# A two-layer graph network: the node table split in two 4-byte parts in place of three bf16 parts, and 14 of 64 rows picked by TensorE

**Profile.** How to read it: one execution, slowest core, us unless ns; L and a number is a source line. 1 busy time by engine, 2 the same in 40 slices (tenths; PEclk the granted TensorE clock), 3 DMA queues, 4 the chain that set the end, 5 groups by cost and what they waited for, 6 DMA issues and landing times.

```text
span 3885.6 us, 43134 instructions
## 1 busy us (share of the span) xinstructions
PE 3134.9 (81%) x16282; PEld 1560.6 (40%) x16282; DVE 2421.6 (62%) x4228; ACT 214.8 (6%) x238; POOL 2919.4 (75%) x3059
## 2 busy tenths in 40 slices
PE   3799999999999999960027999999999999999600
PEld 3445555555444444530013444444444444444300
DVE  4787878787877777771426565555656555565624
ACT  1000000000000000000011010100101010010100
POOL 7777777777777777776777777777777777777767
PEclk7899999999999999985568999999999999999855
DMA  4221212121212212111113222232322223231221
GB/s 128 71 60 40 60 40 59 40 60 40 60 40 49 50 40 60 40 46 43 41 47 93 57 70 78 56 92 56 92 56 64 84 56 92 56 91 40 62 55 41
DMA packets 128947, 233.07 MB, mean 60 GB/s; under 512 B 60464, under 2 KB 110353, under 8 KB 118927
## 3 DMA queue, kind: packets, MB, share of 16 engines
q0 software_dynamic: 97344, 74.95, 12.6%
q10 hardware_dynamic: 8128, 82.24, 5.7%
q1 hardware_dynamic: 23432, 75.33, 5.5%
HBM read 142.88 MB, written 89.43 MB: 60 GB/s over the span
## 4 chain that ended last, share of the span: by engine, by line
POOL 40%; issue 13%; DMA 0%; DVE 0%; POOLq 0%; ACT 0%; DVEq 0%
POOL gath L508 35%; POOL rows_sb L575 5%; DMA rows_sb<-scan_rows,end_sb 0%; DMA scan_rows<-fix,fix_i 0%; DMA gath<-x_rows,idx 0%; DMA fix<-scan_rows,fix_i 0%; DVE scan L828 0%; DMA scan_rows<-scan 0%; DMA x_rows<-x_sb 0%; POOLq L84 0%; POOLq L553 0%; POOL fix L563 0%; DVE rows_sb L960 0%; DVE var L963 0%; DVE mean L958 0%
## 5 line engine op out<-in xcount | busy, mean ns | idle before, releaser
L649 PE MATMUL ps_c<-table,rows_sb 125*128 125x480 bf16 x14400 | 3004.8, 372 | 357.1 <-issue 189.2
L649 PEld LDWEIGHTS ps_c<-table,rows_sb 125*128 125x128 bf16 x14400 | 1420.7, 99 | 1901.3 <-issue 289.7
L508 POOL DMA_INDIRECT gath<-x_rows,idx x1421 | 1346.6, 948 | 442.2 <-issue 432.7
L508 POOL DMA_INDIRECT gath<-c_rows,idx x1379 | 1318.5, 956 | 420.2 <-issue 420.2
L877 DVE TENSOR_TENSOR rows_sb<-ps_c,mask 128x960 f32<-128x960 f32 x240 | 445.7, 1857 | 943.9 <-PE ps_c L649 938.0
L834 DVE TENSOR_TENSOR_SCAN scan<-ps_t,scan,gath 128x64 f32<-128x64 f32 (+1 forms) x2496 | 603.5, 324 | 118.6 <-ACT gath L476 78.3
L861 DVE TENSOR_TENSOR rows_sb<-ps_t,threshold 128x2560 bf16<-128x2560 int16 x240 | 357.9, 1491 | 8.3
L884 DVE TENSOR_REDUCE gath<-rows_sb 128x96 f32<-128x960 f32 x240 | 276.7, 1153 | 8.3
L575 POOL DMA_INDIRECT rows_sb<-scan_rows,end_sb x196 | 208.6, 1064 | 62.0 <-issue 59.1
L785 DVE TENSOR_TENSOR hot_lo<-ps_t,dst_lo 128x2048 bf16<-128x2048 f32 x104 | 236.6, 2275 | 0.0
L788 DVE TENSOR_TENSOR hot_hi<-ps_t,dst_hi 128x1568 bf16<-128x1568 f32 x104 | 184.8, 1777 | 0.0
(11 more groups left out here) (110 smaller groups left out, 402.3 us busy)
## 6 DMA issues: line engine op xcount, KB each, us to landing
scan_rows<-scan ACTq DMA_DIRECT2D x50, 1536.0 KB, 6.5
edge<-edge_attr SPq DMA_DIRECT2D x24, 1536.0 KB
gath<-x_rows,idx POOLq DMA_INDIRECT x1421
gath<-c_rows,idx POOLq DMA_INDIRECT x1379
srcs<-src_tenth SPq DMA_DIRECT2D x48, 320.0 KB
rows_sb<-scan_rows,end_sb POOLq DMA_INDIRECT x196, 2.4
rows_sb<-c_rows SPq DMA_DIRECT2D x1, 2343.8 KB
rows_sb<-x_rows SPq DMA_DIRECT2D x1, 2343.8 KB
```

Of the source, the lines that this page charges most:

```text
L508: pool.indirect_dma_start(gath[:, slot, t * D:(t + 1) * D], None, table, bass.IndirectOffsetOnAxis(ap=idx[:, slot, t:t + 1], axis=0),).the ...
L649: mm = pe.matmul(acc[side][:, g, :], hot_node[0:TP, side, j, g, :], table[0:TP, part, j * W_ROW:(j + 1) * W_ROW], start=(j, part) == (0, 0 ...
```

**Starting point.**

| what | value |
|---|---|
| time, median of 3 runs | 3886.96 us (3884.35 to 3891.77) |
| the profiled execution's own time | 3887.39 us |
| its span | 3885.6 us |
| TensorE matmul busy | 3134.9 us (81%) |
| GpSimd busy | 2919.4 us (75%) |
| VectorE busy | 2421.6 us (62%) |
| ScalarE busy | 214.8 us (6%) |
| matmuls of the picks (L649) | 14,400, busy 3004.8 us |
| gathers of GpSimd (L508) | 1,421 from x_rows, 1,379 from c_rows |

**Computes.**

```python
def L0(h, ...):                      # 12,500 nodes x 48 features, 212,500 edges sorted by dst
    phi_all = h @ phi_w.T + phi_b
    diff = h[dst] - h[src]
    e = diff @ theta_w.T + theta_b + phi_all[src]
    out = jax.ops.segment_max(e, dst, num_segments=N_NODES)
    return jnp.where(jnp.isneginf(out), 0.0, out)

def L1(node_feat, edge_feat, src, dst, eps):
    m = jax.nn.relu(node_feat[src] + edge_feat)
    neigh = jax.ops.segment_sum(m, dst, num_segments=N_NODES)
    return (1.0 + eps[0]) * node_feat + neigh

x = _layernorm(x + L0(x, theta_w, theta_b, phi_w, phi_b, src, dst))
x = _layernorm(x + L1(x, edge_attr_48, src, dst, eps))
```

**Patch.** The table is held as two parts of type float32r (4 bytes an element) in place of three bf16 parts, so that one step takes 20 matmuls in place of 30. Its columns are ordered (feature, row) in place of (row, feature), so the masked product reads and writes in one order. TensorE picks 14 steps of 64 (seven groups) in place of ten, and GpSimd gathers 50. VectorE still makes the 0/1 matrices in bf16; ScalarE copies each to a 4-byte matrix (node_wide), which TensorE then reads. The histogram's batches are halved to eight steps and spread over the groups. To make room, a_sb and edge share one buffer, small tiles share others, the preparation of the source indices moves to the start, and the first two loads of edge features move behind the load of layer 1's table.

```diff
@@ -5,6 +5,7 @@
 
 def gnn_resnorm(nc, x, src, dst, src_t, edge_attr, theta_w, theta_b, phi_w, phi_b, eps, out, shapes):
     fp32, bf16, i32, i16 = mybir.dt.float32, mybir.dt.bfloat16, mybir.dt.int32, mybir.dt.int16
+    fp32r = mybir.dt.float32r
     ALU, ACT, AX = mybir.AluOpType, mybir.ActivationFunctionType, mybir.AxisListType
 
...
     HI = NP // P
-    B = 16
+    B = 8
     BATCHES = T // B
+    BATCHES_OF = [(0, 1), (2, 3), (4,), (5,), (6,), (7,)]
     TAIL_STEPS = sum(TAIL)
     TAIL_BATCHES = [B] * (TAIL_STEPS // B) + ([TAIL_STEPS % B] if TAIL_STEPS % B else [])
     HUGE = 3.4028234e38
...
-    SPLITS = 3
+    SPLITS = 2
     W_ROW = R * D
     GROUP = 2
-    PICKED = 10
+    PICKED = 14
     GROUPS = PICKED // GROUP
     POOLED = T - PICKED
...
         x_sb = sb("x_sb", [P, K, D], fp32)
-        a_sb = sb("a_sb", [P, K, D], fp32)
+        spread = sb("spread", [P, 2 * T * D], fp32)
+        a_sb = spread[:, 0:K * D].rearrange("p (k d) -> p k d", d=D)
+        edge = spread[:, :].rearrange("p (s n) -> p s n", s=2)
         rows_big = sb("rows_sb", [P, SPAN, D], fp32)
         rows_sb = rows_big[:, 0:K, :]
...
-        table = sb("table", [P, SPLITS, SPAN * D], bf16)
+        table = sb("table", [P, SPLITS, SPAN * D], fp32r)
+        node_wide = sb("node_wide", [P, 2, J, GROUP, P], fp32r)
         threshold = sb("threshold", [P, J, P], i16)
         srcs = sb("srcs", [P, 2, PICKED * P], i16)
...
         dst_lo = sb("dst_lo", [P, STEPS], bf16)
-        scratch = edge[:, 0, 0:STEPS]
+        hot_both = sb("hot_both", [P, 2 * B * (HI + P) // 2], fp32)
+        hot_lo = hot_both[:, 0:B * P].bitcast(bf16).rearrange("p (s b l) -> p s b l", s=2, b=B)
+        hot_hi = hot_both[:, B * P:B * (P + HI)].bitcast(bf16).rearrange("p (s b l) -> p s b l", s=2, b=B)
...
@@ -159,11 +164,9 @@
         fix_i = sb("fix_i", [P, 1], i32)
         fix = sb("fix", [P, D], fp32)
 
-        count = sb("count", [HI, P], fp32)
-        has_h = sb("has_h", [HI, P], fp32)
-        total = sb("total", [HI, P], fp32)
-        end_f = sb("end_f", [HI, P], fp32)
-        end_i = sb("end_i", [HI, P], i32)
+        count, has_h = (diag[0:HI, h, :] for h in range(2))
+        total, end_f = (hot_both[0:HI, h * P:(h + 1) * P] for h in range(2))
+        end_i = lane_i[0:HI, :]
...
-
-            sp.wait_ge(spread_kept, 3)
-            for slot in range(2):
-                load_edges(slot, slot * T)
 
 
...
+            for slot in range(2):
+                load_edges(slot, slot * T)
             with sp.Fori(1, PAIRS) as pair:
                 for slot in range(2):
...
-                        act.activation(table[0:TP, part, a:b], table_in[:, a:b], ACT.Copy).then_inc(part_made, 1)
+                        act.activation(
+                            table[0:TP, part, a:b].rearrange("p (j d q) -> p j d q", d=D, q=R),
+                            table_in[:, a:b].rearrange("p (j q d) -> p j d q", d=D, q=R), ACT.Copy,
+                        ).then_inc(part_made, 1)
+
+            def widen(number, side, first=False):
+
+                act.wait_ge(node_hot, number + 1)
+                if not first:
+                    act.wait_ge(acc_ready, number - 1)
+                act.activation(node_wide[:, side, :, :, :], hot_node[:, side, :, :, :], ACT.Copy)\
+                   .then_inc(widened, 1)
+
+            def widen_chunk(layer, pair, slot, more=True):
+
+                for i in range(2, GROUPS + 2 if more else GROUPS):
+                    widen(group_number(layer, pair, slot) + i, (slot + 1 + i) % 2)
 
             def store(layer, pair, slot, t0, n):
 
@@ -485,6 +509,8 @@
                     act.activation(rstd[:, 0:n], var[:, 0:n], ACT.Sqrt).then_inc(std_made, 1)
 
             def chunk(layer, pair, slot, t0, n):
+                if has_picked(pair, slot):
+                    widen_chunk(layer, pair, slot, more=tail_number(pair, slot) is None)
                 if layer == 1:
                     move_edges(pair, slot, n)
                     relu(pair, slot, n)
@@ -492,6 +518,8 @@
 
             for layer in range(2):
                 table_parts(layer)
+                for i in range(2):
+                    widen(group_number(layer, 0, 1) + i, i % 2, first=layer == 0)
                 for slot in range(2):
...
-                pe.wait_ge(node_hot, number + 1)
+                pe.wait_ge(widened, number + 1)
                 if not first:
                     pe.wait_ge(acc_free, number - 1)
                 for g in range(GROUP):
                     for j in range(J):
                         for part in range(SPLITS):
-                            mm = pe.matmul(acc[side][:, g, :], hot_node[0:TP, side, j, g, :],
+                            mm = pe.matmul(acc[side][:, g, :], node_wide[0:TP, side, j, g, :],
                                            table[0:TP, part, j * W_ROW:(j + 1) * W_ROW],
                                            start=(j, part) == (0, 0), stop=(j, part) == (J - 1, SPLITS - 1))
                 mm.then_inc(acc_ready, 1)
@@ -656,7 +684,8 @@
                     number = group_number(layer, pair, slot) + i
                     pick_group(number, (slot + 1 + i) % 2, first=first and i < 2)
                     if counted and i > 0:
-                        count_batch(pair * (2 * BATCHES) + (slot * BATCHES + i - 1), (i - 1) % 2, B)
+                        for b in BATCHES_OF[i - 1]:
+                            count_batch(pair * (2 * BATCHES) + (slot * BATCHES + b), b % 2, B)
 
             for b in range(BATCHES):
                 count_batch(b, b % 2, B)
@@ -668,8 +697,8 @@
             number = group_number(0, PAIRS, 0)
             pick_group(number, 1)
             for b, n in enumerate(TAIL_BATCHES):
-                if b + 1 < GROUPS:
-                    pick_group(number + b + 1, b % 2)
+                if b % 2 == 0 and b // 2 + 1 < GROUPS:
+                    pick_group(number + b // 2 + 1, (b // 2) % 2)
                 count_batch(MAIN * BATCHES + b, b % 2, n, last=b == len(TAIL_BATCHES) - 1)
 
             pe.wait_ge(totals, 1)
...
+            dve.tensor_scalar(src_flat, src_flat.bitcast(i32), 0.1, -0.45, ALU.mult, ALU.add).then_inc(src10_made, 1)
+            dve.tensor_scalar(src_floor, src_nat, 0.1, -0.45, ALU.mult, ALU.add).then_inc(src10_made, 1)
+            dve.wait_ge(src10_made, 1)
+            dve.tensor_scalar(src_flat, src_flat, ROUND, None, ALU.add).then_inc(src10_made, 1)
+            dve.wait_ge(src10_made, 2)
...
+            dve.wait_ge(src10_made, 8)
+
             dve.wait_ge(w_loaded, 64)
             dve.tensor_tensor(phi2[:, :, :], phi2[:, :, :], theta2[:, :, :], ALU.subtract).then_inc(prep, 1)
...
+                if not (isinstance(number, int) and number < 2):
+                    dve.wait_ge(widened, number - 1)
                 dve.tensor_tensor(
                     hot_node[:, (slot + 1 + i) % 2, :, :, :],
                     src_w.rearrange("p (g e) -> p g e", g=GROUP).unsqueeze(1).to_broadcast([P, J, GROUP, P]),
...
-                    picked.rearrange("p (g d r) -> p g r d", g=GROUP, d=D),
-                    acc[(slot + 1 + i) % 2].rearrange("p g (r d) -> p g r d", d=D),
-                    mask[:, i * GROUP:(i + 1) * GROUP, :].unsqueeze(3).to_broadcast([P, GROUP, R, D]),
+                    picked.rearrange("p (g d r) -> p g d r", g=GROUP, d=D),
+                    acc[(slot + 1 + i) % 2].rearrange("p g (d r) -> p g d r", d=D),
+                    mask[:, i * GROUP:(i + 1) * GROUP, :].unsqueeze(2).to_broadcast([P, GROUP, D, R]),
                     ALU.mult).then_inc(acc_free, 1)
                 dve.wait_ge(acc_free, number + 1)
                 t = POOLED + i * GROUP
@@ -897,8 +922,10 @@
                 for part in range(SPLITS - 1):
                     for h, (a, b) in enumerate(HALVES):
                         dve.wait_ge(part_made, 2 * SPLITS * layer + 2 * part + h + 1)
-                        dve.tensor_tensor(table_in[:, a:b], table_in[:, a:b], table[0:TP, part, a:b],
-                                          ALU.subtract).then_inc(rest_made, 1)
+                        rest = table_in[:, a:b].rearrange("p (j q d) -> p j q d", d=D, q=R)
+                        dve.tensor_tensor(
+                            rest, rest, table[0:TP, part, a:b].bitcast(fp32)
+                            .rearrange("p (j d q) -> p j q d", d=D, q=R), ALU.subtract).then_inc(rest_made, 1)
                 dve.wait_ge(part_made, 2 * SPLITS * (layer + 1))
                 for i in range(2):
                     node_hot_group(group_number(layer, 0, 1) + i, layer, 0, 1, i)
...
-                    if i < BATCHES:
-                        hot_batch(pair * (2 * BATCHES) + (slot * BATCHES + i), i % 2, t0 + i * B, B)
+                    for b in BATCHES_OF[i] if i + 1 < GROUPS else ():
+                        hot_batch(pair * (2 * BATCHES) + (slot * BATCHES + b), b % 2, t0 + b * B, B)
                 max_chunk(pair, slot, t0, T, first=first)
 
...
```

(46 more changed lines are left out.)

**After the run.** The kernel now needs 9.9% more time.

The changed kernel takes 4274.24 us (median of four runs, 4273.35 to 4274.64), the kernel before 3887.39 us beside it: the ratio is 1.0994, 95% interval [1.0975, 1.1013]. It is slower by 387 us.

The account below looks back on a forecast made before the run. It took GpSimd's gathers to bound layer 0 and the dependency loop layer 1, with the loop longer after the change. Layer 1 +195, layer 0 +110 and -50 elsewhere sum to +255, 4140 us, range 4020 to 4340.

Parts of the forecast that it names:

- the time of a 4-byte group: TensorE's picks: a group falls to 40 matmuls at the same column rate, 40/60 of 12.32 us, or 8.2 us.
- the base of layer 0: Layer 0 before the change: 67.4 us a chunk at GpSimd's gather rate, over a loop of about 66 us.
- what the tails would give back: Outside the chunks: GpSimd runs ahead into the tails and a table part is gone, -50 us.
- ScalarE's widening of the 0/1 matrices: Layer 1: about 2.3 us ahead of TensorE and again, with a 0.6 us edge copy, ahead of edge additions: +5.2 us.
- The shorter masked product: VectorE in layer 1: the contiguous mask product was allowed to give 1 us back.
- layer 1 stood at the loop's 68.4: Layer 1 before the change: the dependency loop binds, 68.4 us from mask to mask.
- the forecast 72: Layer 0 chunk after the change: about 66 us, +4 for groups and about +2.5 for restarts, 72 us.
- a restart at a low clock: TensorE in layer 0: restarting at a low clock after idling adds about 2.5 us a chunk.

**Why the prediction was right.**

The prediction gave 4140 us, in a range from 4020 to 4340; the changed kernel took 4274.24 us, 387 us more than before. The direction and the mechanism were right. Three terms were mis-sized, all towards a smaller loss: the time of a 4-byte group, the base of layer 0, and what the tails would give back. Together they make up the 132 us by which the forecast loss of 255 us was short.

**The main cause.** A chunk's pace moved from GpSimd's gathers, which the change made shorter (50 rows, 62.4 us at 1.25 us a row, in place of 54 and 67.4), to the loop through VectorE, ScalarE and TensorE (VectorE's tail behind the last group, TensorE's restart, and the groups that could not run ahead), which it made longer: from 66.2 to 73.2 us a chunk in layer 0 and from 68.4 to 78.8 in layer 1. Two groups of picks run ahead under VectorE's scan, whatever the count; the others stand behind it, three of five before and five of seven after. So the four rows that GpSimd lost came back as two groups in the loop, and GpSimd's gain became its own waiting, 16 us a chunk in layer 1. In the chunks of layer 1 that the timelines show, the groups behind the scan grew by some 6.5 us (from 39.5 to about 46), TensorE's restart by 1.8 (5.3 to 7.1) and the tail by 2.0 (23.6 to 25.6). With the scan cut to half its features and the same number of matmuls, the chunk got shorter by 5.1 us in layer 1, where 4.9 us were cut, and the kernel took 3974.14 us: the loop through VectorE is the bound. That two groups run ahead is read from the kernel and its timelines; no run had more accumulators or matrix buffers.

**What the picks and the 4-byte operands each cost.** With 14 picks and 20 matmuls a step in bf16, without widening (and so with a less exact row), the kernel took 3996.64 us (one run): 110 us of the loss are there without any 4-byte operand. The other 278 us go with those operands and their widening. With the 4-byte parts kept and ten picks, the kernel took 3884.9 us, 0.9998 of before (0.9988 to 1.0007): the same price costs nothing while GpSimd's rows come last. The loss is the price and the longer loop together, not either alone.

**The step that a group of 40 matmuls costs 40/60 of the 12.3 us of a group before, 8.2 us.** That was the bf16 rate: in the variant with bf16 parts a matmul of a steady group took 202.5 ns (8.10 us for 40). The 4-byte group took 8.66 us, 217 ns a matmul, and its weight loads 188 ns in the steady stretch, against 98 for bf16. Against the forecast 8.2 us five groups behind the scan make 2.3 us a chunk, and that is about what was missing in layer 1: a chunk grew by 10.4 us there, where 8.1 were forecast. The Trainium skill, TensorE: Matmul & The Clock Gate, section Back-to-back issue gap, gives N/2.4 + 2.5 ns as the gap of a single isolated matmul at full clock; an estimate by it for 480 columns is 202.5 ns, which is what the bf16 matmuls took here and the 4-byte ones did not. For a stream of weight loads and matmuls, which this kernel is, the page gives less, about 131 ns at 512 columns; no stretch of these runs shows that. The same page, section Weight-path perf modes, has the fast weight load on only where the input type is not FP32. It does not name float32r; the 188 against 98 ns would fit if that counts as FP32. That the weight load is what lengthens the matmul was not tried.

**The step that ScalarE's widening of the 0/1 matrices stands once ahead of TensorE and once ahead of the edge additions, +5.2 us in layer 1.** This was right. From the mask to TensorE's restart the changed kernel took 7.1 us and the bf16 variant without widening 4.4; from the last group's product to the next mask it was 25.6 against 22.9: 2.7 us at each place. The shorter masked product gave back 1.6 us a chunk where 1 was allowed: without widening, the same two stretches were 5.3 and 23.6 in the kernel before. With two of the edge copies moved ahead of the widening the kernel took 4239.35 us, 35 us less.

**The step that layer 0 stood at 67.4 us a chunk and that layer 1 stood at the loop's 68.4.** VectorE's mean chunk in layer 0 was 66.2 us. Layer 0 was taken at GpSimd's rate, but GpSimd had started ahead, and VectorE was catching it up: it waited for rows in only 10 scans between 500 and 1700 us, 20.1 us in all. The changed kernel's 73.2 us were 1.2 above the forecast 72, and the base 1.2 below its own. In layer 1 the loop did last 68.4 us, but it did not set the time of the kernel before: GpSimd never waited for a scan, and from 2100 to 3700 us the chain that ended last consists of its gathers alone. The two stood 1 us apart, so the forecast lost little by it. In all, the chunks of layer 0 made +162.6 us where +110 was forecast, and those of layer 1 +238.8 where +195 was.

**The step that the tails and a table part less give 50 us back.** All that lies outside the chunks gave 14. Layer 0's tail gave 15.5, but layer 1's cost 6.5, and the table part that is gone is paid for by the copies in the new column order and type, which were not told apart: a copy of 2,400 elements took 4.32 us in place of 2.20, and the subtraction 4.48 in place of 2.65. The stretch from the fix of layer 0 to layer 1's first mask grew by 1.9 us.

**The step that a restart at a low clock adds 2.5 us a chunk in layer 0** was about right. The first group there took 10.36 us against 8.91, and each of two batches of histogram matmuls ahead of it 1.09 against 0.61:

```profile
1022.87 1.09 PE L665 MATMUL ps_hist<-hot_both 128*98 128x128 bf16 x8 [0.92 <-DVE hot_both L817]
...
1023.72 10.36 PE L677 MATMUL ps_c<-table,node_wide 125*128 125x480 f32 x40
...
1034.79 8.91 PE L677 MATMUL ps_c<-table,node_wide 125*128 125x480 f32 x40
...
1043.53 0.61 PE L665 MATMUL ps_hist<-hot_both 128*98 128x128 bf16 x8
```

That is 2.4 us of TensorE's time and some 1.9 of the chunk's, since TensorE waited 0.92 us for its matrices between the two batches in any case. In layer 1 of the changed kernel, after 15.4 us of idle, the first group took 11.2 us against 8.66. The windows of the changed kernel, three in layer 0 and three in layer 1, show the clock (us; busy PE, PEld, VectorE, ScalarE, GpSimd; granted clock; DMA share, GB/s):

```profile
1020.00:1024.00 4.00, 2.22 (x17) 2.01 (x18) 3.97 (x5) 1.16 (x1) 2.83 (x3) 0.50 0.39 123
1024.00:1027.00 3.00, 3.00 (x9) 2.49 (x9) 2.97 (x4) 0.17 (x1) 2.35 (x3) 0.53 0.15 21
1027.00:1033.00 6.00, 6.00 (x29) 5.21 (x28) 3.82 (x4) 2.17 (x1) 4.48 (x6) 1.00 0.13 18
...
3070.00:3073.00 3.00, 2.97 (x8) 2.48 (x8) 1.49 (x1) 1.38 (x1) 2.21 (x3) 0.50 0.94 394
3073.00:3076.00 3.00, 3.00 (x11) 2.57 (x10) 0.00 (x0) 0.96 (x1) 2.27 (x3) 0.69 0.38 132
3076.00:3081.00 5.00, 5.00 (x25) 4.32 (x23) 0.00 (x0) 0.00 (x0) 3.78 (x5) 1.00 0.14 20
```

Behind the idle stretch the granted clock is 0.50 (1.2 GHz), from 1020 to 1024 us and from 3070 to 3073; it is 1.00 (2.4 GHz) from 1027 and from 3076 us on.

**What to carry to other kernels.**

Moving work off an engine that only just sets the pace helps only as far as the next loop is shorter, so measure that loop from its own repeating instruction, not from the busy share of its engines: here TensorE was busy for 92% of layer 0 and 81% of layer 1 in the changed kernel, and a shorter tail of VectorE still shortened every chunk. In a loop where an engine may run a fixed number of groups ahead (two here; no other number was tried), every group added stands in the loop in full, while a shorter group also shortens what is hidden. A conversion on a third engine costs nothing while there is slack and counts at every place where something waits behind it in that engine's program order.

**What the runs showed of the hardware.**

- A matmul of 480 columns with 4-byte float32r operands took 217 ns in a steady stretch, one with bf16 operands 202.5 ns: the 4-byte operands cost 7%.
- The masked product of 960 elements took 1.86 us when it wrote in steps of ten elements (40 bytes) and 1.16 us when input and output ran in one order.
- Copying 2,400 elements with reordering took ScalarE 4.32 us (into float32r) in place of 2.20 (into bf16, in order); order and type were not told apart.
- After 4.5 us of idle in the kernel before and after 15.4 us in the changed kernel TensorE restarted at the same granted clock of 0.50, and the longer idle stretch did not cost more: the first group took 3.1 us longer than a steady one before (15.2 against 12.15), 2.5 us after (11.2 against 8.66).
